# Transposing normalised tokens by DMA instead of on TensorE, after the lead

### What is the reference?

```python
# L0_attn: a diagonal complex state-space layer; L0_ffn: a gated FFN, 8-bit weights
def attn(u):                                   # u: 4 x 4096 x 2048
    Bu = einsum('bld,nd->bln', u, B_bar)       # 32 complex channels
    xs = associative_scan(Lam_bar, Bu)         # along the 4096 tokens
    return 2 * real(einsum('bln,dn->bld', xs, C_tilde)) + D * u
def ffn(x):                                    # 2048 -> 5632 -> 2048
    return qlinear(silu(qlinear(x, wq_gate)) * qlinear(x, wq_up), wq_down)
x = u
x = x + layernorm(attn(layernorm(x)))
x = x + layernorm(ffn(layernorm(x)))
```

### What does the change do?

For passes 1 to 4 both turns are issued as DMA transposes from SyncE's queue, SBUF to SBUF; TensorE and ScalarE no longer take part. Waits on the old counters become waits on the DMA's semaphores. The first two turns of a pass are issued after the stores of the pass before, and the next ones alternate with the loads of token tiles and the spills. The lead stays as it was.

```diff
+        def transpose_a(q, j):
+            fi = fi0(q) + j
+            blk = fi // 2
+            q_.wait_ge(a_app, fi + 1)
+            if blk >= 2:
+                q_.wait_ge(bu_mm, blk - 1)
+            if q >= 2 and j < 4:
+                q_.wait_ge(res_ok, OT[q - 2] + NO[q - 2])
+            q_.dma_start_transpose(
+                t1T[blk % 2].rearrange("p (k t) -> p k t", k=16)[
+                    :, :, (fi % 2) * 128:(fi % 2) * 128 + 128],
+                t1buf[fi % 2][:, :]).then_inc(t1t_in[fi % 4], 16)
+
+        def transpose_x(q, k):
+            q_.wait_ge(xn_ok, OT[q] + k + 1)
...
+            q_.dma_start_transpose(
+                xnt[q % 2][:, 0:16 * PASS[q]].rearrange(
+                    "p (k t) -> p k t", k=16)[
+                    :, :, k * 128:k * 128 + 128],
+                xnbuf[:, :]).then_inc(xnt_in, 16)
...
             if p + 1 < NP:
-                for j in range(4, 2 * NO[p + 1]):
-                    u_tile(p + 1, j)
+                transpose_a(p + 1, 0)
+                transpose_a(p + 1, 1)
+                for j in range(2, 2 * NO[p + 1]):
+                    if j + 2 >= 4 and j + 2 < 2 * NO[p + 1]:
+                        u_tile(p + 1, j + 2)
+                    transpose_a(p + 1, j)
                 for k in range(NO[p + 1]):
                     x1_store(p + 1, k)
+                    transpose_x(p + 1, k)
...
             s_.wait_ge(a_nm, fi + 1)
             if fi >= 2:
-                s_.wait_ge(tp_mm, 2 * tj["a", fi - 2] + 2)
+                if fi - 2 < fi0(1):
+                    s_.wait_ge(tp_mm, 2 * tj["a", fi - 2] + 2)
+                else:
+                    s_.wait_ge(t1t_in[(fi - 2) % 4], t1t_count(fi - 2))
...
-            t.wait_ge(tp_ev, 2 * tj["a", 2 * blk + 1] + 2)
+            if q == 0:
+                t.wait_ge(tp_ev, 2 * tj["a", 2 * blk + 1] + 2)
+            else:
+                for fi in (2 * blk, 2 * blk + 1):
+                    t.wait_ge(t1t_in[fi % 4], t1t_count(fi))
...
-                for j in range(2 * no):
+                for j in range(2 * no if q == 0 else 0):
                     if s == fr[j] + 3:
                         transposes(q, tj["a", fi0(q) + j],
...
-            t.wait_ge(tp_ev, 2 * jobs_through(p))
+            if p == 0:
+                t.wait_ge(tp_ev, 2 * len(tj))
+            else:
+                t.wait_ge(xnt_in, xnt_count(OT[p] + NO[p] - 1))
```

More of the change, by code:

```diff
@@ L205, in build_program @@
     wd_in = [sem(f"wd_in{i}") for i in range(4)]
+    t1t_in = [sem(f"t1t_in{i}") for i in range(4)]
+    xnt_in = sem("xnt_in")
     konst, signs, skip_ok = sem("konst"), sem("signs"), sem("skip_ok")
@@ L260, in build_program, with t1t_count, xnt_count @@
     tj = {}
[L261 to L268, removed]
+    for s in range(LASTSLOT[NO[0]] + 1):
+        for j in range(2 * NO[0]):
+            if s == FRONT[NO[0]][j] + 3:
+                tj["a", j] = len(tj)
+        for k in range(NO[0]):
+            if s == BACK[NO[0]][k] + 8:
+                tj["x", k] = len(tj)
+    def t1t_count(fi):
+        return 16 * sum(1 for f in range(fi0(1), fi + 1) if f % 4 == fi % 4)
+    def xnt_count(go):
+        return 16 * (go + 1 - NO[0])
     wuse = {}
@@ L281, in build_program @@
             spill[OT[q] + k] = (k, scnt[k])
[L283 to L286, removed]
     def s2n(p, dg, ti):
@@ L307, in u_tile @@
                              u_in[b], 16)
+        def transpose_a(q, j):
[12 more added lines that the diff above has]
+            q_.wait_ge(xn_ok, OT[q] + k + 1)
+            if k == 0 and q >= 2:
+                q_.wait_ge(res_ok, OT[q - 2] + NO[q - 2])
+            q_.dma_start_transpose(
[3 more added lines that the diff above has]
+                xnbuf[:, :]).then_inc(xnt_in, 16)
         def x1_store(q, k):
@@ L466, in emit_gpsimd @@
                     if p + 1 < NP:
-                        g.wait_ge(tp_mm, 2 * jobs_through(p + 1))
+                        for j in range(4):
+                            fi = fi0(p + 1) + 2 * NO[p + 1] - 4 + j
+                            g.wait_ge(t1t_in[fi % 4], t1t_count(fi))
+                        g.wait_ge(xnt_in, xnt_count(
+                            OT[p + 1] + NO[p + 1] - 1))
                         g.wait_ge(xn_ok, OT[p + 1] + NO[p + 1])
@@ L536, in evac_a @@
                 s_.wait_ge(bu_mm, blk - 1)
-            if q >= 2 and j < 4:
-                s_.wait_ge(res_ok, OT[q - 2] + NO[q - 2])
             for h in range(2):
@@ L549, in evac_x @@
             n = tj["x", OT[q] + k]
-            if k == 0 and q >= 2:
-                s_.wait_ge(res_ok, OT[q - 2] + NO[q - 2])
             for h in range(2):
@@ L587, in step @@
                         s_.wait_ge(x_nm, go + 1)
-                        if go >= 1:
+                        if 1 <= go <= NO[0]:
                             s_.wait_ge(tp_mm, 2 * tj["x", go - 1] + 2)
+                        elif go > NO[0]:
+                            s_.wait_ge(xnt_in, xnt_count(go - 1))
                         s_.activation(xnbuf[:, :],
@@ L593, in step @@
                                       bias=nm_x[go % 2]).then_inc(xn_ok, 1)
-            else:
+            elif q == 0:
                 for j in range(2 * no):
@@ L726, in insert @@
                 for k in range(no):
-                    if s == bk[k] + 8:
+                    if s == bk[k] + 8 and q == 0:
                         transposes(q, tj["x", OT[q] + k], xnbuf, xn_ok,
@@ L791, in emit_tensor @@
                             t.wait_ge(carry_ok, blk0(p + 1) + NO[p + 1])
-                            t.wait_ge(tp_ev, 2 * jobs_through(p + 1))
                         if dg == 0 and p >= 1:
```

### What did one profiled run look like?

One profiled execution on the slowest core, in us unless ns is written; L12 is line 12 of the kernel. 1 busy time (PEld: TensorE's weight loads), 2 busy tenths in 40 slices (PEclk: granted clock), 3 DMA queues, 4 the chain that ended last, 5 costly groups with the idle time before them and its releaser, 6 DMA issues.

```text
span 2150.3 us, 28676 instructions; the slowest of 8 cores (2131.4 to 2150.3 us)
## 1 busy us (share of the span) xinstructions
PE 1972.1 (92%) x11056; PEld 1061.5 (49%) x11056; DVE 724.0 (34%) x1125; ACT 530.5 (25%) x582; POOL 356.1 (17%) x550
## 2 busy tenths in 40 slices
PE   2589989999998999999999899999998999879896
PEld 2378854454443444455444344444443444468753
DVE  5657234444510232444431123242400222221134
ACT  4485300653330000464431000161310000111101
POOL 2033310122211100021211100012111200023200
PEclk9799999999999999999999999999999999989998
DMA  7578975744456342763465444363645444298954
GB/s 240 194 263 281 349 301 222 267 166 157 176 177 244 136 158 108 237 238 133 176 216 208 154 162 151 128 235 137 215 177 205 136 155 162 86 342 306 351 218 174
DMA packets 87827, 437.60 MB, mean 204 GB/s; under 512 B 10128, under 2 KB 10128, under 8 KB 66576
## 3 DMA queue, kind: packets, MB, share of 16 engines
q0 software_dynamic: 75024, 346.59, 45.3%
q1 hardware_dynamic: 12672, 89.18, 12.0%
HBM read 229.68 MB, written 33.55 MB: 122 GB/s over the span
## 4 chain that ended last, share of the span: by engine, by line
PE 82%; DMA 9%; DVE 3%; issue 2%; ACT 2%; POOL 0%; DVEq 0%; SPq 0%; ACTq 0%; POOLq 0%
PE ps L800 28%; PE ps L760 25%; PE ps L772 25%; DMA arena<-wg 7%; PE ps L664 2%; PE ps L680 1%; DMA arena<-by 1%; DMA out<-arena 1%; DVE arena L945 1%; PE ps L708 1%; PE ps L710 1%; ACT L632 1%; DVE arena L1057 0%; DMA arena<-x1sp 0%; DVE arena L1009 0%
## 5 line engine op out<-in xcount | busy, mean ns | idle before, releaser
L760 PE MATMUL ps<-arena 128*128 128x512 bf16 (+1 forms) x3520 | 666.2, 344 | 76.4 <-DMA arena<-wg 63.6
L772 PE MATMUL ps<-arena 128*128 128x512 bf16 (+1 forms) x3520 | 652.7, 339 | 13.4 <-ACT arena L632 12.8
L800 PE MATMUL ps<-arena 128*128 128x512 bf16 x2816 | 608.6, 379 | 0.0
L760 PEld LDWEIGHTS ps<-arena 128*128 128x128 bf16 x3520 | 350.0, 100 | 360.2 <-issue 100.7
L772 PEld LDWEIGHTS ps<-arena 128*128 128x128 bf16 x3520 | 345.3, 99 | 278.3 <-issue 20.0
L800 PEld LDWEIGHTS ps<-arena 128*128 128x128 bf16 x2816 | 275.5, 98 | 331.8
L1108 DVE SCALAR_TENSOR_TENSOR arena<-ps,arena 128x512 bf16<-128x512 f32 (+1 forms) x220 | 141.4, 643 | 842.2 <-PE ps L772 803.7
L416 POOL DMA_DIRECT2D arena<-wg x220 | 121.8, 554 | 1322.3 <-PE ps L772 1258.4
L632 ACT ACTIVATE arena<-ps,arena 128x512 bf16<-128x512 f32 (+1 forms) x220 | 132.1, 601 | 747.7 <-PE ps L760 747.0
L1117 DVE TENSOR_SCALAR arena<-arena 128x5632 bf16<-128x5632 bf16 x80 | 129.8, 1627 | 309.4 <-DMA arena<-wd 309.3
L604 ACT ACT_TABLE_LOAD x5 | 6.4, 1283 | 642.6 <-DVE arena L1139 642.6
(11 more groups left out here) (112 smaller groups left out, 650.2 us busy)
## 6 DMA issues: line engine op xcount, KB each, us to landing
arena<-wg POOLq DMA_DIRECT2D x220, 512.0 KB, 3.7
arena<-wu POOLq DMA_DIRECT2D x220, 512.0 KB, 4.5
arena<-wd POOLq DMA_DIRECT2D x80, 1408.0 KB, 6.2
arena<-uprev SPq DMA_DIRECT2D x16, 1024.0 KB, 8.2
arena<-u SPq DMA_DIRECT2D x16, 1024.0 KB, 13.3
x1sp<-arena SPq DMA_DIRECT2D x16, 1024.0 KB, 5.5
arena<-x1sp SPq DMA_DIRECT2D x16, 1024.0 KB, 10.5
out<-arena SPq DMA_DIRECT2D x16, 1024.0 KB, 8.3
```

The source lines that it names most:

```text
L760: mm = t.matmul(ffn_bank(p, 2 * hb)[:, 0:n_tok], wgb[b][:, kt * 128:(kt + 1) * 128], xnt[p % 2][:, kt * n_tok:(kt + 1) * n_tok], start=(kt ...
L772: mm = t.matmul(ffn_bank(p, 2 * hb + 1)[:, 0:n_tok], wub[b][:, kt * 128:(kt + 1) * 128], xnt[p % 2][:, kt * n_tok:(kt + 1) * n_tok], start ...
L800: mm = t.matmul(s2_bank_ap(p, dg, ti), Hbuf[:, hb * n_tok + ti * 128: hb * n_tok + (ti + 1) * 128], wdp[r][:, o * 512:(o + 1) * 512], star ...
```

### How fast was the old version?

| | |
|---|---|
| median of 3 runs | 2147.05 us |
| profiled execution, its own time | 2151.8 us |
| its span in the profile (slowest core; all cores 2131.4 to 2150.3) | 2150.3 us |
| busy: TensorE, VectorE, ScalarE, GpSimd | 1972.1, 724.0, 530.5, 356.1 us |
| granted TensorE clock, mean of each core | 0.97 of full speed |
| chain that ended last: TensorE, DMA | 82%, 9% |
| TensorE's waits for gate weights (`L760` for `wg`) | 63.6 us |
| TensorE transposes (`L664`), all / after the lead | 768 / 672 |
| ScalarE evictions of transposes (`L541`) | 64, together 61.8 us |
| DMA moved, mean rate | 437.60 MB, 204 GB/s |

### What was predicted before the run?

The prediction took TensorE to bound the kernel, with DMA a limit beside it in pass 0. Its terms, -27 and -11 us saved and +20 us of waits, gave about -18 us: 2129 us, range 2106 to 2235.

### Faster or slower?

Change in run time: +1.4%.

The changed kernel is slower: 2178.77 us (median of 13 runs, 2159.67 to 2479.18) against 2148.02 us for the kernel before (13 runs, 2144.47 to 2492.99); the ratio is 1.0142, with a 95% interval of 1.0114 to 1.0170, or about 30 us.

A forecast was written before the change was run, and what follows sets the result against it.

The forecast's parts named there:

- Saved on TensorE: Up product's stream: 16 transposes a tile cost 0.89 us; 42 turns give 37 us, 27 in passes 1 to 3, 11 in pass 0.
- Most of the 27 us should stay: Passes 1 to 3: DMA half free, a turn has some 15 us before its result is needed, so most of the saving remains.
- Price of a turn: Each 512 KB DMA turn: lands in about 3.7 us as plain transfer, doubled price near 13.3 us for 1024 KB in loaded queue.
- Pass 0: about 20 us of waits against 11 saved: Pass 0, DMA full: 12 turns take 36 to 48 us of the engines, giving about 20 us of waits against 11 saved.
- The written alternative: Transposes hold DMA engines or SyncE's queue 8 us; pass 0 loses 12 x 8 less 11, Silu stalls later; about 2235; slower 0.43.
- The sum: Whole kernel: -27 -11 +20, about -18 us, giving 2129 us; chance of faster 0.49.

### Why was the prediction wrong?

**Main cause.** The forecast was 2129 us, 18 us faster; the kernel became about 30 us slower (ratio 1.0142). The 12 transposes ("turns", each of one 128-token tile) that run during pass 0 make the loss: its gate and up phase went from 206.9 to 231.9 us in the mean of the cores (from 207.2 to 240.4 us on the slowest), and with those 12 alone put back on TensorE the phase took 208.9 us and the kernel 0.9978 of the time before. In pass 0 the DMA engines were already 0.83 to 0.97 busy without the turns. There a turn of the first kind (a tile normalised for the B product) lands a median of 13.3 us after its issue (up to 20.5), TensorE waits 16.5 us for turns and 13.1 us for Silu, which often stands behind ScalarE's wait for a buffer that a turn still reads (13.0 us), and runs 47 us at the lower granted clock instead of 16 (1.2 GHz, not 2.4). With the weight stream of pass 0 halved the phase was within 1.3 us of the old kernel's with the same halving (206.4 against 205.1 us, one execution each), so it is the sharing with the weights that costs the 25 us. Without that sharing the turns still made TensorE wait (10.6 us for turns, 5.5 for Silu), which used up what it was spared.

**Saved on TensorE: 0.89 us a turn, 27 us in passes 1 to 3 and 11 us in pass 0.** Right for passes 1 to 3 as a price of the work: with the transposes simply left out, they were 23 to 27 us shorter. Not borne out for pass 0, where leaving them out, with ScalarE's copies kept, gave 3.3 us: a matmul that leaves the stream there lets TensorE reach the wait for Silu sooner (7.4 us of such waits, 0.6 before).

**"Most of the 27 us should stay", because DMA is half free in passes 1 to 3.** This step failed, with the largest miss: 1.8 us stayed, and no more than 9 us in two other kernels with the same 30 turns (those of pass 0 put back on TensorE, or the weight stream of pass 0 halved). Against the kernel with the transposes left out, those three passes lost 25 us by the DMA turns (19 and 22 us in the two others): TensorE's idle time in them rose from 42.8 to 59.5 us, nearly all of it waiting for gate and up weights, and the time at the lower clock from 35.8 to 57.2 us. A mean DMA share of 0.50 says nothing on the moments when a turn, a 1 MB token tile and the weights of the next block meet: with only two weight buffers in these passes, a late landing stops TensorE. At one such moment in pass 2 a turn took 28.2 us to land and gate weights 21.3 us (at most 14.2 us in that pass before), and TensorE stood 14.36 us at one gate product.

**Price of a turn: 3.7 us to land as a plain transfer, about double that in a loaded queue, and 3 to 4 us of the engines.** The engines' share was right: 4.1 us each by the queue's packet time. The landing was mis-sized: 8.4 us median in pass 1, where DMA is half free, and 13.3 in pass 0 (turns of the first kind). Part of it can be read in the issue: for these turns SyncE's own instruction took 5.3 us in the median and up to 13.4, against 0.3 us for a store of twice the bytes. "Advanced Engine Details and Errata" of the Trainium skill, section "X-Bar Transpose (TRN2)", says that transpose DMAs are as fast as regular ones. By landing this trace disagrees: no turn landed in under 4.3 us, while the weights' 512 KB had a median of 3.6 us in pass 1.

**Pass 0: about 20 us of waits against 11 saved.** The mechanism was named and its sign was right, but it was too small: the phase lost 25.0 us net. Idle time rose by 27.9 us, 10.7 us of transposes left, and the remaining 7.8 us go with 31 us more at the lower clock, which the sum didn't have at all. The written alternative, slower at about 2235 us, let a turn hold the DMA engines or SyncE's queue some 8 us and pass 0 lose all of it 12 times. Its premise came near, since the turns of the first kind held SyncE 7.3 us in the median there; but a turn cost about 3 us (25.0 and the 10.7 saved, by 12), not 8, and Silu didn't stall in the later passes: in passes 1 to 3 the waits for it are 4.7 us on the slowest core, as before. That the measured time lies inside the stated range owes to this alternative, to which the range was stretched.

**The sum.** In the mean of the cores it is +25.0 us in pass 0, -1.8 in passes 1 to 3, and -2 in pass 4 and the lead: +21 us. The cores also spread further apart, and the time counts the slowest.

**Contention as such.** The section "Queues, rings and completion order" of "DMA: Bandwidth & Descriptors" in the Trainium skill says that each DMA engine alternates between its queues packet by packet. The traces agree in direction: with the weight stream halved, the four later turns of pass 0 landed in 5.6 us instead of 14.6, and with turns added the gate weights of pass 0 landed in 8.4 us (median) instead of 5.9. The alternation itself isn't visible in them.

**What stays open.** Why turns in pass 2 meet worse moments than in pass 1 (gate weight waits 22.2 against 12.1 us, mean of the cores, with 12 turns in either) was not tried; neither was a schedule that gives the turns of pass 0 more slots. The turns also stand before token tiles in SyncE's order, and VectorE's wait for those rose from 8.9 to 21.5 us in pass 0; with the weight stream halved it was still 15.4 us beside a net loss of 1.3, so the order alone doesn't make the loss, but no run changed it.

### What carries over to other kernels?

Work taken off the busiest engine and given to DMA is worth only what the stage's DMA can still take: price it stage by stage, and ask of a half-free DMA whether a burst delays transfers that have one block of slack. Price a DMA transpose by issue and landing (here medians of 8 to 13 us for 512 KB), not by its bytes, and compare that with the time until the first reader or the next writer of its buffer. A turn whose result nobody wants soon isn't free either: four of them, alone there, cost pass 0 8.3 us, most of it through waits for weights and the lower clock after them.

### What did the runs show of the hardware?

- One DMA transpose of 128x2048 bf16 is some 2,080 packets under 512 B (87,360 more for 42 turns) and held SyncE's queue 3.6 us in the median (1.4 to 13.4; 5.3 for those of the first kind), where a plain 1 MB store held it 0.3 us.
- Long waits of TensorE were paid partly twice: in the first 80 us of pass 0 the mean granted clock fell to 0.80, and 16 matmuls of 256 columns took 3.57 us after a 9 us wait instead of 1.91.
- Leaving 11 us of transposes off TensorE in pass 0, with ScalarE's copies kept, gave 3.3 us: the waits for ScalarE's Silu rose from 0.6 to 7.4 us.
